# Typed attention layer: one product over 128 rows for each head's strip, and a new order of the lanes

## What was changed

The transposed tile now holds the same rows twice: `ends` gets its values into columns 0 to 63 and again into columns 64 to 127. ScalarE rounds all 128 rows, and VectorE overwrites rows 64 to 127 with the low halves, so that high and low halves stand one above the other in one tile. The matrix `one_row` has for each head two rows of ones (one in the upper half, one in the lower), four matrices in place of two. One product over 128 rows gives a head's strip. Some small tiles share one buffer. The strings of lanes of all five engines are other ones.

```diff
-        unit, one_row = sb("unit", [P, 2]), sb("one_row", [P, 2, P], F32R)
+        one_row = sb("one_row", [P, H2, P], F32R)
...
-        lr_half = [[h[:, half, 0:N] for half in (0, 1)] for h in qk]
+        lr_halves = [h[:, 0, 0:N] for h in qk]
...
-                    nc.scalar.activation(lr_half[l][0], b[1][:, 0, :], ACT.Copy).then_inc(sem(l, "C", "lr_ready"), 1)
+                    nc.scalar.activation(lr_halves[l], b[1][:, 0, :], ACT.Copy).then_inc(sem(l, "C", "lr_ready"), 1)
...
                     for h in range(H2):
-                        strip = slice(HD * (h % 2), HD * (h % 2 + 1))
-                        for half in (0, 1):
-                            m = mm(b[h % 2][:, h // 2, :], one_row[strip, h // 2, :], lr_half[l][half][strip, :], half == 0, half == 1)
-                        m.then_inc(sem(l, "C", "s_psum"), 1)
+                        mm(b[h % 2][:, h // 2, :], one_row[:, h, :], lr_halves[l], True, True).then_inc(sem(l, "C", "s_psum"), 1)
...
-            for u in range(2):
-                V.tensor_reduce(unit[:, u:u + 1], ident[:].rearrange("p (h d) -> p h d", d=HD)[:, :, 2 * TYPES * u:2 * TYPES * u + 1], AX.XY, ALU.add)\
-                    .then_inc(ones_set, 1)
-            dve.wait_ge(ones_set, LANES + 2)
-            for u in range(2):
-                V.tensor_copy(one_row[:, u, :], unit[:, u:u + 1].broadcast_to([P, P])).then_inc(ones_set, 1)
+            for h in range(H2):
+                c = HD * (h % 2) + 2 * TYPES * (h // 2)
+                V.tensor_reduce(unit[:, h:h + 1], ident[:].rearrange("p (a d) -> p a d", d=2 * HD)[:, :, c:c + 1], AX.XY, ALU.add).then_inc(ones_set, 1)
+            dve.wait_ge(ones_set, LANES + H2)
+            for h in range(H2):
+                V.tensor_copy(one_row[:, h, :], unit[:, h:h + 1].broadcast_to([P, P])).then_inc(ones_set, 1)
...
-                    V.tensor_copy(ends[l][:, t, :].rearrange("p (r c) -> p r c", c=HD)[:, 0:2, 0:4 * TYPES],
-                                  b[t][:, 1, 0:EC].rearrange("p (r c) -> p r c", r=2)).then_inc(sem(l, "C", "ends_ready"), 1)
+                    V.tensor_copy(ends[l][:, t, :].rearrange("p (w r c) -> p w r c", w=2, c=HD)[:, :, :, 0:4 * TYPES],
+                                  b[t][:, 1, 0:EC].rearrange("p (w r c) -> p w r c", w=1, r=2).broadcast_to([P, 2, 2, 4 * TYPES]))\
+                        .then_inc(sem(l, "C", "ends_ready"), 1)
...
-                    V.tensor_tensor(lr_half[l][1], b[1][:, 0, :], lr_half[l][0].bitcast(F32), ALU.subtract).then_inc(sem(l, "C", "lr_low"), 1)
+                    V.tensor_tensor(lr_halves[l][2 * HD:], b[1][2 * HD:, 0, :], lr_halves[l][2 * HD:].bitcast(F32), ALU.subtract).then_inc(sem(l, "C", "lr_low"), 1)
...
 ORDER = {
-    "sync": ("1210223130231030"),
+    "sync": ("2301121320230130"),
```

More of the change, by code:

```diff
@@ L38 @@
 EVEN = 0.25 * N * N
-OTHERS = 1 + 8 + TYPES * (1 + H2 * 3) + (TYPES - 1) * H2 + 1
+OTHERS = 2 + 8 + TYPES * (1 + H2 * 3) + (TYPES - 1) * H2 + 1
 ROWS = ["bv", "bo0", "ln1_g", "ln1_b", "b2", "ln2_g", "ln2_b", "l1_bias", "l2_g", "l2_b", "bo3"]
@@ new lines @@
+    "gpsimd": ("001102110331122222113101311222221021113013020222331300033133210121321330001121201311322103220302230221113312003332332230"
+        "0030020330300300"),
+    "scalar": ("000011100001110100201122323231112102113010110332320110121221132312202022000012202223211231231223211112333101312232111111"
+        "111111331002310333322211221212222031122111212211132113311211011123222001112213121132223120222112110031022111132231022300"
+        "211001113313331303333303222223300100201201103322330232330033203233311223321020323330313020322020002200210000010333201121"
+        "132132101031003211110002133023333200130033013300021003333330200023020013232323122212220222200303023312232233230222202333"
+        "02323223302333000122332203010002002000010021113333301013100310333300133330100131100001100333310033000030"),
@@ new lines @@
+    "tensor": ("000011010101010201013212012323121031321131201012203112311220012233020120012122021212111212222212111122031313131213202321"
+        "210313111312020323302301201110213213113122112211231311310131131232220021010132112133212310232012201321021310231123212213"
+        "211001113313233232132200112001013213331123012303032032130322331032321320323103320302012002021020130031200310122332220022"
+        "210301030121302323032032031103301023003303230203302030021031133333232302322202003003331302002232323230232021020033220200"
+        "20320312333202020100021013233131030030330130133101303101303013001013030103030030"),
@@ new lines @@
+    "vector": ("000001120011210010011001311320121223032312110233212132132013302023132112120210122211122102111021112221201111221322311231"
+        "201021113112303112222021113212131012330121222211031132110201101320132131023212210231233333221210221311012103021130101221"
+        "323301302321110230300120113203233331031232101321223131221302332130332001203013022330110313110130322031023303202123130003"
+        "110210203232112103032103112121312300211320220020223020330230031203032322000231332010120132132013303123232330200232230333"
+        "320321302302202332302311032000232032230232033322330000302312001032020001102030303033203030310010330033303010033101301230"
+        "0303010013030130"),
@@ L199, in build @@
         st, mv = each("st", [P, NT, 6]), each("mv", [P, NT, 2])
-        var, rstd = each("var", [P, NT]), each("rstd", [P, NT])
+        small = each("small", [P, 8])
+        var, rstd, beyond_col = ([a[:, c:d] for a in small] for c, d in ((0, NT), (NT, 2 * NT), (2 * NT, 2 * NT + 1)))
         hst, hmv = each("hst", [P, 8, 6]), each("hmv", [P, 8, 2])
@@ L203, in build @@
         deg = each("deg", [P, 3, NT])
-        beyond_col, beyond_flag = each("beyond_col", [P, 1]), each("beyond_flag", [P, 1], I32)
+        beyond_flag = each("beyond_flag", [P, 1], I32)
+        unit = hst[0][:, 0, 0:H2]
         adjn = [a[:].bitcast(F32) for a in adji]
@@ L529, in _ @@
                     pe.wait_ge(bias_wide, KT)
-                    pe.wait_ge(ones_set, LANES + 4)
+                    pe.wait_ge(ones_set, LANES + 2 * H2)
                     for d in range(KT):
@@ L858, in _ @@
                         two = [P, NT, N]
-                        V.tensor_tensor(lr[l], lr_half[l][0].bitcast(F32), lr_half[l][1].bitcast(F32), ALU.add).then_inc(sem(l, "C", "others"), 1)
+                        V.tensor_copy(lr[l][0:2 * HD], lr_halves[l][2 * HD:].bitcast(F32)).then_inc(sem(l, "C", "others"), 1)
                         dve.wait_ge(sem(l, "C", "others"), nth("C", "others", at, 1))
+                        V.tensor_tensor(lr[l][0:2 * HD], lr[l][0:2 * HD], lr_halves[l][0:2 * HD].bitcast(F32), ALU.add).then_inc(sem(l, "C", "others"), 1)
+                        dve.wait_ge(sem(l, "C", "others"), nth("C", "others", at, 2))
                         for strip in range(2):
@@ L864, in _ @@
                                     .then_inc(sem(l, "C", "others"), 1)
-                        n = 9
+                        n = 10
                         for t in range(TYPES):
```

## The program it belongs to

```python
h = einsum('bnd,hde->bhne', x, W)                  # 4 heads of 64
e_src = einsum('bhne,hte->bhtn', h, a_src)         # 5 types
e_dst = einsum('bhne,hte->bhtn', h, a_dst)
weight = 0
for t in range(5):
    mask = (adj == t + 1)
    weight += mask * (e_src[:, :, t, :, None] + e_dst[:, :, t, None, :])
weight = leaky_relu(weight, 0.01)
weight = where(adj == 0, -1e9, weight)
attention = softmax(weight)
dst = attention @ h + bias                         # then relu, + h, layer norm per head
```

## The kernel as it stood

| | before |
|---|---|
| median of 3 runs | 544.57 us (543.96 to 546.7) |
| profiled execution | 544.4 us |
| its span, slowest core | 542.6 us |
| spans of the 8 cores | 539.7 to 542.6 us |
| granted TensorE clock, 8 cores | 0.984 to 0.991 |
| TensorE busy | 503.7 us, 93% |
| VectorE busy | 433.8 us, 80% |
| ScalarE busy | 366.8 us, 68% |
| GpSimd busy | 162.0 us, 30% |

### Its profile

One profiled execution on the slowest core, in us unless ns is written; L12 is line 12 of the kernel. 1 busy time (PEld: TensorE's weight loads), 2 busy tenths in 40 slices (PEclk: granted clock), 3 DMA queues, 4 the chain that ended last, 5 costly groups with the idle time before them and its releaser, 6 DMA issues.

```text
span 542.6 us, 11804 instructions; the slowest of 8 cores (539.7 to 542.6 us)
## 1 busy us (share of the span) xinstructions
PE 503.7 (93%) x4170; PEld 420.0 (77%) x4170; DVE 433.8 (80%) x1635; ACT 366.8 (68%) x1086; POOL 162.0 (30%) x155
## 2 busy tenths in 40 slices
PE   2999999999999999997999999999999998877997
PEld 1889878977888789765888778997698977547765
DVE  5678673779898889897999776898985989898753
ACT  3388985327829726799538976579846248983994
POOL 1710032345163231430537002073431551045000
PEclk9878999999999999999999999999999999998999
DMA  7930000000000010001000010100000000000001
GB/s 219 310 125 2 3 0 2 1 2 2 1 21 2 1 60 1 2 1 40 5 18 1 2 59 9 34 1 1 2 2 0 2 1 1 2 1 2 2 21 58
DMA packets 10657, 13.83 MB, mean 25 GB/s; under 512 B 992, under 2 KB 9312, under 8 KB 10592
## 3 DMA queue, kind: packets, MB, share of 16 engines
q1 hardware_dynamic: 10592, 13.03, 8.0%
HBM read 10.93 MB, written 2.10 MB: 24 GB/s over the span
## 4 chain that ended last, share of the span: by engine, by line
PE 60%; DVE 16%; ACT 15%; issue 3%; POOL 3%; DMA 1%; DVEq 0%; SPq 0%; ACTq 0%; POOLq 0%
PE bank L502 48%; PE bank L601 8%; ACT pr L465 7%; ACT pT L472 4%; DVE pr L831 3%; PE bank L543 2%; DVE st L769 2%; DVE pT L850 1%; POOL rstd L349 1%; DMA pT<-wqkv 1%; PE bank L625 1%; ACT pr L460 1%; DVE z L792 1%; DVE x L785 1%; DVE x L988 1%
## 5 line engine op out<-in xcount | busy, mean ns | idle before, releaser
L465 ACT ACTIVATE pr<-pr,nmax 128x256 f32<-128x256 f32 x320 | 159.6, 509 | 13.5 <-DVE nmax L831 11.5
L349 POOL TENSOR_TENSOR rstd<-var,power 128x2 f32<-128x2 f32 x48 | 35.5, 741 | 256.2 <-DVE var L774 256.0
L831 DVE CUSTOM_DVE_ANT_0 pr<-bank,mask 128x256 f32<-128x256 f32 x256 | 94.1, 420 | 20.0 <-PE bank L502 19.7
L472 ACT ACTIVATE pT<-bank 128x512 f32<-128x512 f32 x160 | 92.4, 598 | 21.8 <-PE bank L601 21.0
L601 PE MATMUL bank<-ident,pr 128*128 128x128 f32 x640 | 93.7, 280 | 8.5 <-ACT pr L465 5.8
L601 PEld LDWEIGHTS bank<-ident,pr 128*128 128x128 f32 x640 | 72.1, 142 | 24.3 <-ACT pr L465 10.7
L502 PE MATMUL bank<-qk 32*128 32x256 f32 x768 | 59.5, 295 | 6.9 <-DVE qk L823 2.2
L465 ACT ACTIVATION_READ_ACCUMULATOR pr<-pr,nmax 128x1 f32 x320 | 64.4, 201 | 0.0
L502 PEld LDWEIGHTS bank<-qk 32*128 32x128 f32 x768 | 48.7, 186 | 18.8 <-issue 3.9
L502 PE MATMUL bank<-w_s,pr 128*128 128x256 f32 x256 | 59.9, 381 | 0.0
L442 ACT ACTIVATE qk<-bank 128x512 fp32r<-128x512 f32 x32 | 19.1, 597 | 52.5 <-PE bank L543 52.4
(11 more groups left out here) (144 smaller groups left out, 1098.5 us busy)
## 6 DMA issues: line engine op xcount, KB each, us to landing
x<-x SPq DMA_DIRECT2D x8, 256.0 KB, 3.3
adji<-adj SPq DMA_DIRECT2D x8, 256.0 KB, 5.6
out<-x SPq DMA_DIRECT2D x8, 256.0 KB, 2.1
pT<-w SPq DMA_DIRECT2D x1, 1024.0 KB, 13.1
w_s<-w SPq DMA_DIRECT2D x1, 1024.0 KB, 11.4
pT<-wqkv SPq DMA_DIRECT2D x1, 768.0 KB, 7.1
rows_s<-rows SPq DMA_DIRECT2D x1, 768.0 KB, 11.2
pr<-wqkv SPq DMA_DIRECT2D x1, 768.0 KB, 11.4
```

What stands on the lines that cost most here:

```text
L349: nc.gpsimd.tensor_tensor(rstd[l][:], var[l][:], power[:, 0:NT], ALU.pow).then_inc(sem(l, s, "ln_rstd"), 1)
L465: nc.scalar.activation(pr[l][:, h % GROUP, t, :], pr[l][:, h % GROUP, t, :], ACT.Exp, scale=-1.0, bias=nmax[l][:, h, t:t + 1], accum_out=r ...
L472: nc.scalar.activation(pT[l][:, h % GROUP], b[h % 2][:], ACT.Copy).then_inc(sem(l, s, "pT_ready"), 1)
L831: V.tensor_tensor_reduce(pr[l][:, h % GROUP, t, :], b[h % 2][:, t, :], mask[l][:, t, :], -QSCALE, HUGE, ALU.add, ALU.min, nmax[l][:, h, t: ...
```

## A guess before measuring

The prediction took TensorE, busy for 503.7 of 542.6 us, as the bound. It put the products' change at 0 to 1 us and the new order at 5 us either way, leaning fast: 543.3 us, within 537.0 to 549.0.

## On the chip

Run time went down by 1.0%.

The kernel is faster by 1.0%: 540.37 us, the median of 5 runs (539.04 to 540.56), against 544.57 us, and the ratio is 0.990 with a 95% interval of 0.987 to 0.993. In the profiled execution the cores' spans went from 539.7 to 542.6 us down to 535.2 to 538.6 us.

A forecast was written before the change was run, and what follows sets the result against it.

The forecast's parts named there:

- the side to which it leaned: Whole kernel, new order of lanes: 5 us allowed either way, with a slight lean to the fast side.
- TensorE bounds the kernel.: Whole kernel: TensorE is busy for 503.7 of 542.6 us and holds 60% of the chain that ended last.
- Four full products in place of eight small ones end the strips step 0.11 us earlier, worth 0.6 to 0.9 us.: Strips step of each of eight graphs: ends after 0.62 us in place of 0.73, full products starting 0.11 us apart.
- The wider copies into the ends cost at most 0.6 us.: VectorE's sixteen copies, 80 values in place of 40: 191 ns each now, under 0.23 us for 128 values; half hidden.
- The new order can touch only the 38.9 us in which TensorE idles, and may give 5 us either way.: All engines' strings: rearranging moves waits about within TensorE's 38.9 us idle, some 8 before the weights arrive; direction unknown.

## Afterwards

### Why the prediction was right in its range and wrong about the cause

The main cause of the 1.0% is the new order of the lanes, and not the new products: with the new strings and the old products the kernel took 539.5 us against 547.4, a ratio of 0.986 (0.983 to 0.989), and with the new products and the old strings 548.2 us, a ratio of 1.002 (1.000 to 1.004). About half of what the order gives comes from one stall in the first 25 us that it avoids, together with the fall of TensorE's clock that mostly follows it.

- The prediction said 543.3 us, 537.0 to 549.0, and gave faster by over 0.5% a chance of 0.35. It came to 540.4 us: inside the range, on the side to which it leaned, by 4.2 us where it expected 1.3. It said itself that its rows did not tell which way the order would go, so that the side is luck, and the range, 12 us wide, took in either way.
- **TensorE bounds the kernel.** This held: it is busy for 93% of the span before and after, and holds 59% of the chain after.
- **Four full products in place of eight small ones end the strips step 0.11 us earlier, worth 0.6 to 0.9 us.** This missed. Over all cores the step's median is 0.73 us after and 0.74 before. The small products run two at a time, so that four pairs are replaced by four full products, and both start at 0, 0.22 to 0.23, 0.34 and 0.46 us of the step. The prediction reckoned with 0.11 us for each of these distances, the price in a long stream, and missed that the first one is 0.22 us. Next to no time was saved, although 32 matmuls went.
- **The wider copies into the ends cost at most 0.6 us.** They cost 43 ns each, 0.7 us for sixteen, a little over the bound. With the step above this fits the sign of the products alone, 0.2% or 1.1 us slower, but does not account for all of it, even if every copy was waited for; whether the rest comes from the old order not fitting the new steps was not tried.
- **The new order can touch only the 38.9 us in which TensorE idles, and may give 5 us either way.** This is the step that failed where most of the gain lies. The idle time of the slowest core shrank by 2.5 us of the 4.0 us, and the start-up shows why idle time was the wrong bound: in the kernel before, TensorE was busy for all of 35 to 40 us on core 0 and did 30 matmuls at a clock of 0.50, where the kernel after did 45 at 1.00. Seven of eight cores of before fell to 0.83 to 0.91 of the clock between 20 and 60 us, against one of eight after (two more had 0.96). Busy time is not at full speed by itself, and an order that avoids a wait can shorten it.

The mechanism, with what shows it. In the old order VectorE scales lane 2's layer norm right ahead of lane 0's q and k. GpSimd is at work on lane 1's residual then. VectorE's two instructions take 0.73 us when undisturbed. They took 1.0 us on one core and 1.7 to 2.2 us on the other seven, ending 0.15 us after an instruction of GpSimd. On these seven TensorE waited 1.2 to 1.7 us for lane 0's k, in place of 0.56, and its clock fell in the 20 us that followed.

Put back into the new order by moving this one step by one place, the stall took TensorE's wait from 0.5 to 1.3 us or more on seven of eight cores of the profiled execution; all seven fell, and the eighth, with 0.61 us, did not. The kernel then took 542.3 us and a ratio of 0.993 (0.991 to 0.996), where the new order without the stall had 539.5 us and 0.986. By the times that is 2.8 us, by the ratios 0.75% or 4.1 us, and by the mean spans of the cores 2.5 of 5.5 us, on two chips: about half of what the order gives, or somewhat less. Not all of it is the clock: in one of the five executions the cores' mean clock was 0.994, as with the new order, and their mean span still 1.7 us longer. What the moved step costs besides the stall was not separated from it.

With the step moved behind k in the old order the kernel won 0.4% (0.2 to 0.6%), and half of the cores still fell, because the stall now held up the first row maximum; the four that fell waited 0.9 us or more for it, the four that did not 0.54 us or less.

Over the 72 cores of all nine profiles, TensorE waited 0.89 us or more at lane 0's first two scores on 30, and 29 of them had a mean clock of 0.91 or less from 20 to 60 us (the one that kept it waited 1.07 us). The 42 others waited 0.61 us at most, and 13 of them fell too, to 0.91 or 0.96, so the long wait nearly always brings the fall, and a short one does not exclude it.

What it costs is partly given back: core 6 of the kernel before stood 5.8 us behind core 2 of the same program at 68 us, with its clock full again, and 3.3 us behind when TensorE had done 555 of its 560 steps. Core 2 itself ran below full clock (0.83) between 110 and 120 us, and 1.2 us of the difference went between TensorE's 103rd and 182nd step.

The rest is not explained to the same degree. Another 1.2 us is won between about 115 and 190 us: that stretch took 74.1 to 74.2 us in the five kernels that had the new order there, and 75.4 us in the four with the old one, whichever their products. TensorE idles 3.0 us in it with the new order and the old products, 3.4 to 3.5 us with the old order and the old products, which is less than half of the 1.2 us, and no single step was isolated. What lies behind 190 us could not be told from nothing: with the new order up to there and the old one behind, the ratio was 0.989 (0.987 to 0.992), and with all of it new 0.986 (0.983 to 0.989), on another chip.

### What to carry to other kernels

Before a rearrangement is priced by an engine's idle time, look at the granted clock by stretches on every core: a fully busy engine at the lower level is time to be won, and a wait of 1.3 to 1.6 us ahead of it came here with a loss of about 2.5 to 4 us. Where VectorE and GpSimd both work from SBUF, look for VectorE instructions that take a multiple of their usual time and end just behind a GpSimd instruction, and keep them off the stretch in front of TensorE's next inputs; moving one step cost 0.75% in one order and gave 0.4% in the other. Fewer matmuls are not less time where the small ones run in pairs in their row tiles. Hybrids of two fixed orders have a seam that costs on its own account (1.8 us here), so ratios of parts need the times along the way beside them. And where every execution's clocks are on record, compare the profiled execution with the others: here it was the slowest of its kernel.

### What the runs showed of the hardware that was not expected

- A VectorE scaling instruction (128x256 fp32 from and to SBUF) takes 0.40 us when undisturbed, and up to 1.46 us beside GpSimd in lane 2's first layer norm. All 32 of those, over the nine profiles, that took 0.82 us or more ended 0.14 to 0.16 us after an instruction of GpSimd. Some shorter ones were stretched to 0.5 to 0.8 us without such an end, while GpSimd was at the first instruction of a residual.
- One program on eight cores splits by the arrival of one load: on core 2 of the kernel before GpSimd waited 0.76 us for it, and VectorE's scaling met only the last 0.55 us of its instruction and took 1.0 us in all in place of 1.7 to 2.2. This core alone kept the clock of 1.00 from 20 to 60 us, with a span of 539.7 us against 541.3 to 542.6.
- The clock fell behind a wait of 1.2 to 1.7 us although TensorE was busy for 5.3 to 5.8 of the 7 us from 17 to 24 us on those cores; on the cores of the kernel after it was busy for 6.5 us. The fall came at about 24 us on some cores and at about 34 us on others.
- Four products over 128 rows (fp32r, 256 columns) take as long as eight over 32 rows, since these start two at a time: 0.73 and 0.74 us, medians of 64 steps each.
